# One kernel, one chip: two of eight state rows multiplied on Pool, and the state sums in fours

## The diff under test

In the first three groups Pool, not VectorE, multiplies rows 6 and 7 of the state by k, under a semaphore of its own; VectorE's scans of these rows wait for it. In the same groups the sums are issued in two steps of four rows, each after four products, in place of four steps of two. The rows hold the value features in another order (0, 2, 1, 3, 4, 6, 5, 7). The last group keeps all products on VectorE and its sums in pairs. The lists of all four engines are reordered; those of TensorE, VectorE and Pool are shown around the state of the second and third group.

```diff
+IN_FOURS = GROUPS - 1
 BY_DMA = GROUPS - 1
 SETS_PE = 1
+KV_DVE = 6
...
-J_AT = [0, 2, 4, 6, 1, 3, 5, 7]
+J_AT = [0, 2, 1, 3, 4, 6, 5, 7]
...
-    scores.0.3:4375 scores_rest.0.3 gate_in.0.1:6 bonus.0.1:3 norm_turn.2.2:4 wkv_sum.0.1:2 wkv_sum.1.1 mlp_up.0.2:7
-    attended_turn.1.3:1 attention_out.1.3:3 bonus.0.2:1 wkv_sum.0.2:3 gate_in.0.2:0 ffn_value.0.1:6 norm_turn.2.3:5
-    wkv_sum.1.2 mlp_up.0.3:7 mlp_up.1.3:5 mlp_up.2.3:4 wkv_sum.2.2 wkv_sum.3.2 mlp_down.0.3:1 heads_turn.0.2:3 mlp_down.1.3
-    warm.7.0:1 lora_in.0.3:3 mix.0.3:1064 ffn_key.0.2:3 kvr.0.3:1 decay_in.0.3:0 kvr.1.3:6 spread.0.3:14 decay_out.0.3:60
-    spread.1.3:13 spread.2.3:45 kvr.2.3:0 spread.3.3:36 ffn_gate.0.2:1 wkv_sum.0.3:5 gate_in.0.3:4 wkv_sum.1.3 warm.8.0:6
+    value.0.3:1 norm_turn.2.2:6 wkv_sum.0.1:3 mlp_up.0.2:4 mlp_up.1.2:0 mlp_up.2.2:6 mlp_up.3.2:0 mlp_down.0.2:1 wkv_sum.1.1
+    norm_turn.2.3:3 wkv_sum.0.2:7 mlp_up.0.3:1 mlp_up.1.3:3 mlp_up.2.3:0 wkv_sum.1.2 mlp_down.0.3:6 heads_turn.0.2:2
+    warm.7.0:6 norm_turn.4.2:6 lora_in.0.3:5 mix.0.3:6270 ffn_key.0.2:5 kvr.0.3:6 decay_in.0.3:2 kvr.1.3:6 spread.0.3:07
+    spread.1.3:34 decay_out.0.3:26 spread.2.3:01 spread.3.3:37 ffn_gate.0.2:4 kvr.2.3:1 bonus.0.3:5 wkv_sum.0.3:7 warm.8.0:3
...
-    masking.6.2 masking.7.2 row_maxima.4.2 shifting.4.2 row_maxima.5.2 row_maxima.6.2 mixing.4.1 row_maxima.7.2 kv.0.1
-    scan.2.1 prod.1.1 kv.3.1 kv.4.1 prod.2.1 kv.5.1 residual.1.2 norm_stats.2.2 norm_moments.2.2 scan.3.1 norm_var.2.2
-    masking.0.3 masking.1.3 prod.3.1 row_maxima.0.3 masking.2.3 scan.4.1 bonus_value.0.1 row_maxima.1.3 kv.6.1 scan.5.1
-    kv.7.1 scan.6.1 prod.4.1 prod.5.1 scan.7.1 prod.6.1 prod.7.1 masking.3.3 shifting.0.3 row_maxima.2.3 heads_out.0.1
+    mixing.4.1 masking.7.2 row_maxima.4.2 shifting.4.2 row_maxima.5.2 shifting.5.2 kv.0.1 kv.1.1 row_maxima.6.2
+    row_maxima.7.2 shifting.6.2 shifting.7.2 scan.0.1 scan.1.1 kv.2.1 prod.0.1 weight_sums.1.2 attended_norm.1.2 kv.3.1
+    scan.2.1 prod.1.1 scan.3.1 residual.1.2 norm_stats.2.2 kv.4.1 norm_moments.2.2 prod.2.1 norm_var.2.2 masking.0.3
+    scan.6.1 prod.5.1 prod.6.1 scan.7.1 masking.3.3 prod.7.1 row_maxima.2.3 gating.0.1 heads_out.0.1 shifting.0.3
...
-    rsqrt.2.1 bias_residual.2.1 mix_add.3.0 mix_add.4.0 rk_product.0.0 mask_bias.0.2 mask_bias.1.2 mask_bias.2.2
-    mask_bias.7.2 mix_add.4.1 rk_product.0.1 bias_residual.2.2 rsqrt.2.2 mask_bias.0.3 mask_bias.1.3 mask_bias.2.3
-    edge_in.1.2 mix_add.3.2 mask_bias.4.3 mask_bias.5.3 mask_bias.6.3 mask_bias.7.3 rk_product.0.2 mix_add.4.2
+    mix_add.2.0 mix_add.3.0 rsqrt.2.1 bias_residual.2.1 mix_add.4.0 rk_product.0.0 kv.6.0 kv.7.0 mask_bias.0.2 mask_bias.1.2
+    mask_bias.7.2 kv.6.1 rk_product.0.1 kv.7.1 rsqrt.2.2 mask_bias.0.3 mask_bias.1.3 mask_bias.2.3 mask_bias.3.3
+    edge_in.1.2 mix_add.3.2 mask_bias.4.3 mask_bias.5.3 mask_bias.6.3 mask_bias.7.3 rk_product.0.2 kv.6.2 mix_add.4.2 kv.7.2
...
+def by_pool(j, n):
+    return n < BY_DMA and j >= KV_DVE
...
-        freed_by |= {f"spread{q}": (s_kv, S2, SET * q + 1) for q in range(SETS)}
+        freed_by |= {f"spread{q}": (s_kv, KV_DVE, SET * q + 1) for q in range(SETS)}
...
 
             def wkv_sum(q, n):
 
-                until(s_prod, S2 * n + SET * (q + 1))
+                many = RJ if n < IN_FOURS else SET
+                until(s_prod, S2 * n + many * (q + 1))
                 if q == 0:
                     claim("wkv", n)
                 ps = banks[BANKS["wkv", n][0]]
-                for k in range(SET):
-                    j = SET * q + k
+                for k in range(many):
+                    j = many * q + k
                     at = slice(32 * (J_AT[j] % RJ), 32 * (J_AT[j] % RJ) + 32)
                     sel = C_HEADS + J_AT[j] // RJ * 32
                     mm(ps[at, 0:HALF * width(n)], C[:, sel:sel + 32], lines(wkv[:, j], n), J_AT[j] < RJ, J_AT[j] >= RJ,
...
             def kvr_out(i, n):
                 act.wait_ge(s_kvr_mm, 3 * n + i + 1)
                 if old(n) and i == 1:
-                    act.wait_ge(s_kv, S2 * old(n))
+                    act.wait_ge(s_kv, KV_DVE * old(n))
+                    act.wait_ge(s_kv_pool, (S2 - KV_DVE) * old(n))
                     act.wait_ge(s_rk, old(n))
...
                     dve.wait_ge(s_decay, 2 * n + 2)
                 if j % SET == 0:
                     dve.wait_ge(s_state, SETS * n + j // SET + 1)
-                dve.wait_ge(s_kv, S2 * n + j + 1)
+                if by_pool(j, n):
+                    dve.wait_ge(s_kv_pool, (S2 - KV_DVE) * n + j - KV_DVE + 1)
+                else:
+                    dve.wait_ge(s_kv, KV_DVE * n + j + 1)
                 line = lines(wkv[:, j], n)
                 v.tensor_tensor_scan(line, lines(dec, n), line, 0.0, ALU.mult, ALU.add).then_inc(s_scanned, 1)
...
+            def kv(j, n):
+                pool.wait_ge(s_kvr_ev, 3 * n + 2)
+                pool.wait_ge(s_spread[j // SET], 16 * SET * (n + 1))
+                k = in_line(kT, n).rearrange("p (c t) -> p c t", t=SEQ)[:, :, 0:SEQ - 1]
+                line = runs(wkv[:, j], n)[:, :, 1:]
+                g.tensor_tensor(line, line, k, ALU.mult).then_inc(s_kv_pool, 1)
+
```

More of the change, by code:

```diff
@@ L93 @@
[L93 to L102, removed]
@@ L124 @@
[L124 to L142, removed]
+    key.1.0:2 attention_out.0.0:5 value.0.1:4 value.1.0:5 norm_turn.1.0:1 probs_turn.0.1:0 query.1.0:2 probs_turn.1.1:4
@@ new lines @@
+    scores.1.0:1367 scores_rest.1.0 probs_turn.2.1:4 weigh.0.1:02 probs_turn.3.1:1 weigh.1.1 weigh.2.1 weigh.3.1 key.1.1:7
+    probs_turn.4.0:0 attended_turn.0.1:2 weigh.4.0:05 attention_out.0.1:1 probs_turn.5.0:2 probs_turn.6.0:6 probs_turn.7.0:3
+    weigh.5.0 weigh.6.0 weigh.7.0 attended_turn.1.0:7 norm_turn.1.1:5 attention_out.1.0:0 query.1.1:5 value.1.1:0
+    scores.1.1:5736 norm_turn.2.0:2 scores_rest.1.1 mlp_up.0.0:1 mlp_up.1.0:7 mlp_up.2.0:5 mlp_down.0.0:7 mlp_up.3.0:0
+    mlp_down.1.0 mlp_down.2.0 mlp_down.3.0 probs_turn.4.1:0 probs_turn.5.1:5 norm_turn.0.2:6 probs_turn.6.1:7 weigh.4.1:03
@@ new lines @@
+    weigh.5.1 weigh.6.1 probs_turn.7.1:7 norm_turn.3.0:6 weigh.7.1 query.0.2:7 lora_in.0.0:6 attended_turn.1.1:3
+    mix.0.0:0512 attention_out.1.1:3 kvr.0.0:5 decay_in.0.0:2 kvr.1.0:5 decay_out.0.0:23 spread.0.0:51 kvr.2.0:2
+    norm_turn.2.1:1 key.0.2:5 value.0.2:1 mlp_up.0.1:3 mlp_up.1.1:2 bonus.0.0:5 mlp_up.2.1:3 scores.0.2:2076 scores_rest.0.2
+    mlp_down.0.1:3 gate_in.0.0:1 mlp_up.3.1:5 mlp_down.1.1 wkv_sum.0.0:4 wkv_sum.1.0 mlp_down.2.1 heads_turn.0.0:7 key.1.2:6
+    mlp_down.3.1 value.1.2:5 probs_turn.0.2:4 probs_turn.1.2:0 y_turn.0.0:0 weigh.0.2:74 weigh.1.2 wkv_out.0.0:3
@@ new lines @@
+    probs_turn.2.2:6 probs_turn.3.2:0 weigh.2.2 weigh.3.2 norm_turn.3.1:0 attended_turn.0.2:7 norm_turn.4.0:0
+    attention_out.0.2:4 lora_in.0.1:0 mix.0.1:4763 ffn_key.0.0:0 norm_turn.1.2:7 kvr.0.1:6 query.1.2:7 decay_in.0.1:3
+    scores.1.2:6412 scores_rest.1.2 decay_out.0.1:03 ffn_gate.0.0:7 kvr.1.1:1 spread.0.1:72 norm_turn.0.3:3 probs_turn.4.2:5
+    kvr.2.1:1 ffn_value.0.0:2 weigh.4.2:53 probs_turn.5.2:7 probs_turn.6.2:0 probs_turn.7.2:4 weigh.5.2 weigh.6.2 weigh.7.2
+    key.0.3:1 attended_turn.1.2:3 query.0.3:5 attention_out.1.2:3 scores.0.3:1407 scores_rest.0.3 bonus.0.1:3 gate_in.0.1:5
@@ new lines @@
+    value.0.3:1 norm_turn.2.2:6 wkv_sum.0.1:3 mlp_up.0.2:4 mlp_up.1.2:0 mlp_up.2.2:6 mlp_up.3.2:0 mlp_down.0.2:1 wkv_sum.1.1
+    mlp_down.1.2 heads_turn.0.1:5 mlp_down.2.2 mlp_down.3.2 probs_turn.0.3:3 probs_turn.1.3:0 probs_turn.2.3:7
+    probs_turn.3.3:6 weigh.0.3:31 weigh.1.3 weigh.2.3 weigh.3.3 y_turn.0.1:6 key.1.3:5 norm_turn.3.2:1 attended_turn.0.3:6
+    wkv_out.0.1:3 attention_out.0.3:6 lora_in.0.2:3 value.1.3:1 mix.0.2:3627 norm_turn.1.3:0 norm_turn.4.1:4 query.1.3:3
+    kvr.0.2:4 scores.1.3:3752 scores_rest.1.3 kvr.1.2:1 kvr.2.2:7 decay_in.0.2:2 spread.0.2:15 probs_turn.4.3:2
@@ new lines @@
+    decay_out.0.2:73 probs_turn.5.3:2 probs_turn.6.3:4 weigh.4.3:26 weigh.5.3 probs_turn.7.3:5 weigh.6.3 weigh.7.3
+    ffn_key.0.1:5 attended_turn.1.3:2 bonus.0.2:6 attention_out.1.3:4 ffn_value.0.1:5 ffn_gate.0.1:4 gate_in.0.2:2
+    norm_turn.2.3:3 wkv_sum.0.2:7 mlp_up.0.3:1 mlp_up.1.3:3 mlp_up.2.3:0 wkv_sum.1.2 mlp_down.0.3:6 heads_turn.0.2:2
+    mlp_up.3.3:5 mlp_down.1.3 mlp_down.2.3 y_turn.0.2:2 mlp_down.3.3 wkv_out.0.2:2 warm.5.0:6 warm.6.0:5 norm_turn.3.3:5
+    warm.7.0:6 norm_turn.4.2:6 lora_in.0.3:5 mix.0.3:6270 ffn_key.0.2:5 kvr.0.3:6 decay_in.0.3:2 kvr.1.3:6 spread.0.3:07
@@ new lines @@
+    spread.1.3:34 decay_out.0.3:26 spread.2.3:01 spread.3.3:37 ffn_gate.0.2:4 kvr.2.3:1 bonus.0.3:5 wkv_sum.0.3:7 warm.8.0:3
+    warm.9.0:4 gate_in.0.3:3 wkv_sum.1.3 wkv_sum.2.3 wkv_sum.3.3 warm.10.0:5 heads_turn.0.3:5 ffn_value.0.2:7
+    wkv_fold.0.3:34 y_turn.0.3:1 wkv_out.0.3 warm.11.0:7 norm_turn.4.3:7 warm.12.0:4 ffn_key_last.0.3:47 ffn_gate.0.3:3
+    ffn_value.0.3:74""",
+    "act": """
+    norm.0.0 normed.0.0 norm.0.1 key_out.0.0 query_out.0.0 normed.0.1 key_out.0.1 probs_exp.0.0 value_out.0.0 init_exp.0.0
```

(81 more changed lines are left out.)

62 lines of the change are left out of this document (20 added, 42 removed).

## The program it belongs to

```python
def step(s, rkvw):
    r_t, k_t, v_t, w_t = rkvw
    a = k_t[..., :, None] * v_t[..., None, :]
    out = jnp.einsum('bhi,bhij->bhj', r_t, u * a + s)
    s = a + w_t[..., :, None] * s
    return (s, out)
...
_, out = jax.lax.scan(step, s0, rkvw)
...
og = ((og - m) / jnp.sqrt(va + 1e-05)).reshape(b, l, e) * gn_w + gn_b
x1 = x + og * g @ Wo.T
```

## Where the time went without the edit

| what | value |
|---|---|
| median of 3 runs | 333.1 us (331.71 to 333.33) |
| profiled execution | 333.29 us, span 331.2 us |
| TensorE busy | 301.7 us (91%) |
| VectorE busy | 259.3 us (78%) |
| ScalarE busy | 163.5 us (49%) |
| Pool busy | 105.9 us (32%) |
| granted TensorE clock, mean | 0.985 |

### Profiler output for the unedited kernel

How to read it: one execution, slowest core, us unless ns; L and a number is a source line. 1 busy time by engine, 2 the same in 40 slices (tenths; PEclk the granted TensorE clock), 3 DMA queues, 4 the chain that set the end, 5 groups by cost and what they waited for, 6 DMA issues and landing times. The chain is left out here.

```text
span 331.2 us, 6349 instructions
## 1 busy us (share of the span) xinstructions
PE 301.7 (91%) x2382; PEld 226.7 (68%) x2382; DVE 259.3 (78%) x539; ACT 163.5 (49%) x344; POOL 105.9 (32%) x112
## 2 busy tenths in 40 slices
...
GB/s 200 242 288 212 204 22 2 0 35 0 2 34 191 1 2 34 0 1 92 133 2 0 2 1 2 33 33 190 2 0 32 3 0 2 1 0 0 3 32 32
DMA packets 9262, 17.08 MB, mean 52 GB/s; under 512 B 2192, under 2 KB 5520, under 8 KB 8720
## 3 DMA queue, kind: packets, MB, share of 16 engines
...
## 5 line engine op out<-in xcount | busy, mean ns | idle before, releaser
L663 PE MATMUL bank<-hT,W 128*128 128x256 f32 x224 | 52.1, 383 | 2.6 <-ACT hT L1000 2.5
L663 PEld LDWEIGHTS bank<-hT,W 128*128 128x128 f32 x224 | 41.9, 191 | 11.6 <-ACT hT L1000 5.9
L1450 DVE TENSOR_TENSOR_SCAN wkv<-dec,wkv 128x512 f32<-128x512 f32 x32 | 38.5, 1218 | 0.0
L663 PE MATMUL bank<-xm,W 128*128 128x256 f32 (+1 forms) x160 | 36.8, 399 | 0.3 <-POOL xm L1651 0.3
L1634 POOL TENSOR_TENSOR probs<-probs,mask1b 128x512 f32<-128x512 f32 x16 | 22.8, 1446 | 39.1 <-DVE probs L1296 39.1
L663 PEld LDWEIGHTS bank<-xm,W 128*128 128x128 f32 (+1 forms) x160 | 25.9, 181 | 12.1 <-issue 6.5
L1296 DVE TENSOR_TENSOR probs<-bank,mask 128x512 f32<-128x512 f32 x32 | 20.6, 680 | 13.9 <-issue 7.7
L663 PE MATMUL bank<-W,hidden 128*128 128x256 f32 x128 | 29.7, 381 | 0.0
L1608 POOL TENSOR_TENSOR rstd<-var_eps,minus_half 128x2 f32<-128x2 f32 x8 | 5.6, 698 | 73.5 <-DVE var_eps L1270 73.5
L663 PEld LDWEIGHTS bank<-W,hidden 128*128 128x128 f32 x128 | 23.8, 190 | 4.9 <-ACT hidden L1088 1.1
L1301 DVE TENSOR_REDUCE row_max<-probs 128x8 f32<-128x512 f32 x32 | 21.5, 676 | 6.6 <-POOL probs L1634 6.6
...
## 6 DMA issues: line engine op xcount, KB each, us to landing
...
```

What stands on the lines that cost most here:

```text
L663: return nc.tensor.matmul(o, lhsT, rhs, start=start, stop=stop, **kw)
L1450: v.tensor_tensor_scan(line, lines(dec, n), line, 0.0, ALU.mult, ALU.add).then_inc(s_scanned, 1)
```

## Timing with the edit

The edit cost 0.62% of the run time.

The changed kernel took 334.9 us (median of 20 runs, 332.53 to 337.62), the kernel before 332.45 us (20 runs, 331.41 to 333.55). The ratio is 1.0062, with a 95% interval of 1.004 to 1.0085: slower by 0.6%, where faster was forecast. The ratios of this document are worked out from the fast runs and not from the medians, so one slow run of the changed kernel (337.62 us) and one of an experiment (439.08 us, at a mean granted clock of 0.651) are in the medians alone. The profiled execution took 336.21 us, its span 334.4 us.

What follows compares the result with a forecast made beforehand. TensorE was taken to bound the kernel around the second group's state work. About 3 us off through the sums and 0.5 us through spreads and shorter end waits gave 329.6 us, range 325 to 334.

Steps and rivals of the forecast that it cites:

- the sums in fours: First three groups, TensorE: row sums as two fours a group save at most 4.5 us, about 3 us coming through.
- smaller things: Spreads on different row groups in the last group and shorter waits of the end: about 0.5 us off.
- a small gain for VectorE: VectorE in the first three groups: 4.0 us of products leave, 3 us contention is charged, about 1 us gained.
- the new lists: Reordered engine lists: no cost in the main forecast; only the slower outcome has later fours idling TensorE some 1 us a group.
- the price of a Pool product: VectorE beside Pool's six products: half of the slowdown from 0.67 to 1.69 us charged six times, 3 us.
- slower case: Pool products each hold VectorE 1.0 us and later fours idle TensorE 1 us a group: about 336 us; slower 0.16.
- 2.1 for the products: VectorE, if every Pool product holds it a full 1.0 us: 6.1 us lost against 4.0 gained.
- 3 for idle TensorE: First three groups: the fours' later start in the new order leaves TensorE idle some 1 us a group.
- two thirds: Share of TensorE's 4.5 us saving on the sums expected to come through, 3 us; the rest becomes waits.

## Looking back

### Why the prediction was wrong

**The main cause.** The prediction had 329.6 us: 3 us off through the sums in fours, 0.5 us through smaller things, and Pool's products of k a small gain for VectorE. Measured were 334.9 us. The sums in fours made the kernel faster, and each of the two other parts of the change, taken alone, cost more than the fours gave. The ratios to the kernel before of four kernels that all have the sums in fours, with 95% intervals:

| | all lists as before | the new lists |
|---|---|---|
| all products of k on VectorE | 0.9944 (0.9921 to 0.9968) | 1.0109 (1.0072 to 1.0147) |
| rows 6 and 7 on Pool | 1.0083 (1.0057 to 1.0109) | 1.0062 (1.004 to 1.0085) |

In the lists of before, Pool's six products cost a factor of 1.0083 / 0.9944 = 1.014, some 4.6 us. With the products on VectorE, the new lists cost 1.0109 / 0.9944 = 1.017, some 5.5 us. The two do not add up: with one of them in, the other costs nothing that can be told from zero, as the intervals of the three slow kernels overlap. So either is enough to turn the gain into a loss, and of the four only the kernel without both is faster than before. Two steps of the prediction failed: the price of a Pool product, and the new lists, which its forecast took as free.

**The price of a Pool product** is a term that was mis-sized. The prediction charged VectorE half a microsecond for each of the six, 3 us, against 4.0 us saved. In the lists of before VectorE was busy 258.9 us with the fours alone and 261.9 us with Pool's products as well, though 4.0 us of work had left it: its other instructions took 7.0 us longer, 1.17 us for each Pool product against 0.67 us saved. Rows show most of it: beside each of the six Pool products one VectorE instruction took 1.0 to 1.1 us longer than it does otherwise, 6.3 us together (a scan took 2.27 in place of 1.21, a product 1.67 in place of 0.66, a subtraction of the row maximum 1.80 in place of 0.68). The prediction's slower case had Pool's products hold VectorE for a full 1.0 us each, and that came about. Its 336 us does not follow from its terms: 333.1 + 2.1 for the products + 3 for idle TensorE is 338.2, or 333.7 with the 4.5 us of the sums taken off.

The Trainium skill, page "SBUF — State Buffer", section "Who interferes with whom", says that a VectorE instruction with two inputs in SBUF contends with a GpSimd (Pool) instruction that reads SBUF, and that the ports they share are an exclusive lock. These traces agree, with 1.0 to 1.1 us lost to an instruction that met a Pool product.

**In the changed kernel the price was partly a wait.** Its VectorE was busy 1.1 us less than before, where the prediction had about 1 us. That agreement is luck: VectorE also stood 2.28 us waiting for the bonus, held up by Pool's product of r and k, which is not one of the six and took 3.21 us (1.73 before). Meanwhile Pool began two of the six beside an idle VectorE (2.47 us for both). With VectorE's bonus product moved to the end of the first group's state, that wait was gone and VectorE was busy 261.5 us, 3.3 more. The wait had only stood in for the contention.

**The new lists were taken as free.** The prediction priced reordering only in its slower case, at 1 us a group. Measured, the new lists with the old work cost 1.1%, 4.0 us by the medians (335.75 against 331.73). One place of the loss can be read in the traces. An MLP product of 8 matmuls, 1.7 us (`mlp_down.2.1`), stands ahead of the turn of the first group's heads (their transposition on TensorE) in the new lists and behind it in the old. The turn comes later, and while VectorE then normalises the heads TensorE lacks that work: it waits 1.0 us for the normalised heads and 0.8 us for the gated ones, in all seven profiles with the new lists and in none of the three with the old. With the old work in the new lists, 2.3 of the 3.1 us that the profile lost behind its first token-shift product were lost by the turn of the second group's heads. No run put this MLP product back alone, so this part is read from the traces and not shown, and the rest of the lists' loss stays open.

**What held.** The fours took 4.1 us off TensorE's sums (4.5 forecast), 1.07 us for four sums and 1.05 for two. The Trainium skill, page "TensorE: Matmul & The Clock Gate", section "Why this matters for your kernels", has matmuls with few output rows run side by side when each lands in its own column group; the trace agrees, with four sums in the time of two.

In the old lists the fours and the new row order together gave 0.56% (0.3 to 0.8), 1.9 us: a little under half of the 4.1, where two thirds were forecast. The prediction had the rest turn into waits for scans and products. The profile shows otherwise: from the turn of the first group's heads to that of the third's, TensorE had 3.7 us less work and 1.7 us more idle time, and only 0.3 us of its waits was for a VectorE product on the state. The 0.5 us for the last group's spreads and the end is told apart by no run.

**The clock.** In the profile of the changed kernel the last stretch was 2.3 us longer, with TensorE twice at 1.2 GHz after waiting; the profile of before had none there. Over its runs the mean granted clock was 0.981; in the runs of the kernel before that went beside the first experiments it was 0.990. So some of the loss may come through the clock. It wasn't shown to be a cause of its own: with two more products that kept the end of a profile at full clock (23.9 us), the ratio stayed 1.0063.
